# Operand transfers placed one by one in the planned order, and the second batch's projection in the first half of unit 0

## The edit

`FrontPlan` gets a list `to_issue` of transfers, each with a planned time, and puts each into the list of steps when the planned time of TensorE has reached it. The transfers of unit 1 and of unit 2 stand 1400 ns apart, the first 13000 ns (unit 1) or 5000 ns (unit 2) after the planned end of the last part that they read; those of a later unit stand 2400 ns apart. The plan lets the first pass of a unit begin 4000 ns after the unit's last transfer (9000 ns after each of unit 0's four sets). The second batch's projection falls due from the start of unit 0's scores to half of its score columns.

```diff
--- before.py
+++ after.py
@@ -135,7 +135,7 @@
 
 
     LAG, PE_LAG, ROWS_LAG = 80, 190, 3000
-    FIRST_X, NEXT_X = 6500, 1300
+    FIRST_X, NEXT_X, STORED = 6500, 1300, 5000
 
     def __init__(self):
         self.steps = []
@@ -153,7 +153,7 @@
         self.turned_ring, self.divided_ring, self.sums_at = {}, {}, 0
         self.banks, self.bank_at, self.ring_clear = list(SCORE_BANKS), {}, {}
         self.part, self.part_used = 0, [False] * PLACES
-        self.loads, self.fold_at, self.fold_ring = [], None, 0
+        self.to_issue, self.fold_at, self.fold_ring = [], None, 0
 
 
 
@@ -187,7 +187,7 @@
     def project_due(self):
 
         late = self.n_project - 4 * TPB
-        return late < 0 or self.score_columns > UNIT_COLUMNS * (0.1 + late / (4 * TPB))
+        return late < 0 or self.score_columns > UNIT_COLUMNS * 0.5 * late / (4 * TPB)
 
     def chunk_at(self):
         if self.n_chunk == len(self.chunks):
@@ -272,18 +272,29 @@
                 self.stored(step)
 
     def stored(self, step):
-        at = self.pool + 12000
+        at = self.pool + self.STORED
         if step.tile < TPB and step.m == 0:
-            self.steps.append(FirstOperands(step.tile, step.n))
-            self.operands_at[0, step.tile] = at
+            self.to_issue.append((at, FirstOperands(step.tile, step.n)))
         if (step.tile, step.m) == (TPB - 1, 0):
-            self.steps.append(Operands(1, 0, step.n, 0, LOADS))
-            for qt in range(QT):
-                self.operands_at[1, qt] = at + 28000
+            self.load_unit(1, at + 8000, 1400, 0, step.n)
         if (step.tile, step.m) == (TILES - 1, 1):
-            self.steps.append(Operands(2, 0, step.n, 0, LOADS))
-            for qt in range(QT):
-                self.operands_at[2, qt] = at + 28000
+            self.load_unit(2, at, 1400, 0, step.n)
+
+    def load_unit(self, u, at, every, scored, stored):
+
+        self.to_issue += [(at + n * every, Operands(u, scored, stored, n, 1)) for n in range(LOADS)]
+
+    def issue(self):
+
+        self.to_issue.sort(key=lambda entry: entry[0])
+        while self.to_issue and self.to_issue[0][0] <= self.pe:
+            step = self.to_issue.pop(0)[1]
+            self.steps.append(step)
+            if isinstance(step, FirstOperands):
+                self.operands_at[0, step.tile] = self.pe + 9000
+            elif step.first == LOADS - 1:
+                for qt in range(QT):
+                    self.operands_at[step.u, qt] = self.pe + 4000
 
     def chunk(self):
         u, qt, r, heads, c, width, per_bank, last = self.chunks[self.n_chunk]
@@ -340,8 +351,6 @@
         self.act = max(self.act, self.pe + self.PE_LAG) + width / 1.4 + 112
         self.exped_at[n] = self.act + self.LAG
         self.score_columns += width
-        if self.loads and n % 4 == 0:
-            self.steps.append(self.loads.pop(0))
         if not ends:
             return
         ready, selected = self.act + self.LAG, 0
@@ -354,9 +363,7 @@
         self.to_weigh.append((u, qt, kb, q0, at, self.part, self.n_score, selected, ready))
         if qt == QT - 1 and kb == BPB - 1:
             if u + 3 < len(UNITS):
-                self.loads = [Operands(u + 3, self.n_score, 0, n, 1) for n in range(LOADS)]
-                for qt in range(QT):
-                    self.operands_at[u + 3, qt] = self.pe
+                self.load_unit(u + 3, self.pe + 1000, 2400, self.n_score, 0)
             if u == GROUPS + 1:
                 self.steps.append(Residuals(self.divided_ring[GROUPS * QT - 1] + 1))
                 self.steps.append(FoldLoads(self.n_score))
@@ -416,6 +423,7 @@
         self.exped_at[-1] = self.free[slot]
 
     def step(self):
+        self.issue()
         if self.n_chunk == len(self.chunks) and not self.to_send and len(self.slots) == 2:
             self.end_first_pass()
         ready = {name: at for name, at in (("send", self.send_at()), ("divide", self.divide_at()), ("chunk", self.chunk_at()),
@@ -426,6 +434,9 @@
                 self.flush_middles(True)
                 if self.sums:
                     self.take_sums()
+                return True
+            if self.to_issue:
+                self.pe = max(self.pe, self.to_issue[0][0])
                 return True
             return False
         if self.middles and not self.project_due():
@@ -461,7 +472,7 @@
     while plan.step():
         pass
     plan.ring_at = plan.n_ring
-    assert not plan.loads and not plan.folds and plan.n_project == len(plan.projects)
+    assert not plan.to_issue and not plan.folds and plan.n_project == len(plan.projects)
     return plan
```

## The computation

```
def proj(w):
    return (x @ w).reshape(b, l, 16, 16).transpose(0, 2, 1, 3)
q, k, v = (proj(q_w), proj(k_w), proj(v_w))
scores = jnp.einsum('bhid,bhjd->bhij', q, k) / 4.0
scores = scores + alibi                      # -distance * slope of the head
scores = jnp.where(causal, scores, -jnp.inf)
attn = softmax(scores)
out = jnp.einsum('bhij,bhjd->bhid', attn, v)
...
return out @ o_w
```

## Baseline

| | before |
|---|---|
| median of 3 runs | 1617.67 us (1614.21 to 1618.12) |
| the profiled execution's own time | 1619.34 us |
| its span in the trace | 1616.9 us |
| PE (TensorE matmul) busy | 1421.3 us, 88% |
| DVE (VectorE) busy | 1075.9 us, 67% |
| ACT (ScalarE) busy | 854.5 us, 53% |
| mean granted TensorE clock | 0.946 of full speed |
| HBM read, written | 67.77 MB, 23.11 MB |

### Profiler output for the unedited kernel

The page is one execution under the profiler, slowest core; times in us unless marked ns, Lnnn a source line. Parts: engine busy times, 40 slices in busy tenths (PEclk is TensorE's granted clock), DMA queues, the critical chain, the costliest instruction groups (busy, mean ns, idle before and its releaser), DMA issues. The chain is left out here.

```text
span 1616.9 us, 43840 instructions
## 1 busy us (share of the span) xinstructions
PE 1421.3 (88%) x18356; PEld 858.1 (53%) x18356; DVE 1075.9 (67%) x1993; ACT 854.5 (53%) x1783; POOL 240.4 (15%) x380
## 2 busy tenths in 40 slices
PE   7719889939999999999999999799877739999998
PEld 4404344414444444444444445387655429999997
DVE  2317866618888888888888885165356836767676
ACT  2305547625776867767677685664335513333333
POOL 3201021201111211012110120000011531111111
PEclk9868999969999999999999999999888869999999
DMA  7490011590331503314040000263004154545452
GB/s 225 139 131 3 21 61 41 111 100 9 49 42 29 67 11 49 41 30 60 14 93 3 3 3 2 77 265 94 1 1 156 53 177 183 181 176 180 176 184 76
DMA packets 77823, 134.09 MB, mean 83 GB/s; under 512 B 12226, under 2 KB 64443, under 8 KB 72252
## 3 DMA queue, kind: packets, MB, share of 16 engines
q1 hardware_dynamic: 72412, 121.45, 29.9%
q0 software_dynamic: 3408, 8.43, 1.5%
q10 hardware_dynamic: 1808, 1.41, 0.3%
HBM read 67.77 MB, written 23.11 MB: 56 GB/s over the span
## 5 line engine op out<-in xcount | busy, mean ns | idle before, releaser
L1501 DVE TENSOR_REDUCE part_max<-pair 128x2 f32<-128x1024 f32 (+2 forms) x576 | 647.7, 1162 | 182.7 <-PE pair L965 122.8
L1323 ACT ACTIVATE big<-pair 128x512 f32<-128x512 f32 (+1 forms) x1120 | 566.2, 612 | 306.6 <-PE pair L992 304.4
L992 PE MATMUL pair<-big 128*32 128x512 bf16 (+3 forms) x5120 | 347.8, 353 | 63.7 <-DMA big<-max_t 62.0
L965 PE MATMUL pair<-big 128*32 128x512 bf16 (+3 forms) x5120 | 362.3, 354 | 28.3 <-DVE part_max L1501 23.4
L1014 PE MATMUL pair<-big 128*17 128x512 f32 (+3 forms) x2560 | 279.9, 528 | 2.1 <-issue 1.7
L992 PEld LDWEIGHTS pair<-big 128*32 128x32 bf16 x5120 | 126.4, 96 | 233.7 <-ACT big L1323 88.5
L965 PEld LDWEIGHTS pair<-big 128*32 128x32 bf16 x5120 | 135.6, 98 | 203.3 <-DVE part_max L1501 99.7
L1336 ACT ACTIVATE std<-moments,eps_col 128x1 f32<-128x1 f32 (+1 forms) x110 | 32.5, 295 | 264.6 <-DVE moments L1539 262.7
L1867 POOL TENSOR_SCALAR_AFFINE_SELECT big<-big 128x512 f32<-128x512 f32 x128 | 79.9, 635 | 543.0 <-ACT big L1323 542.9
L1231 PE MATMUL pair<-big,tok 128*128 128x128 f32 x1248 | 147.3, 277 | 2.5 <-DMA tok<-big 1.5
L1231 PEld LDWEIGHTS pair<-big,tok 128*128 128x128 f32 x1248 | 146.7, 193 | 5.1 <-DVE big L1767 3.1
(11 more groups left out here) (163 smaller groups left out, 1251.8 us busy)
## 6 DMA issues: line engine op xcount, KB each, us to landing
tok<-big SPq DMA_DIRECT2D x39, 1024.0 KB
big<-in_L_ffn_w SPq DMA_DIRECT2D x16, 1024.0 KB, 12.4
big<-split_dram SPq DMA_DIRECT2D x216, 64.0 KB, 5.2
split_dram<-big SPq DMA_DIRECT2D x32, 384.0 KB, 3.1
big<-split_dram SPq DMA_DIRECT2D x42, 256.0 KB, 7.6
big<-routed_dram SPq DMA_DIRECT2D x39, 129.0 KB, 2.1
tok<-in_L_attn_x SPq DMA_DIRECT2D x8, 512.0 KB, 9.3
big<-in_c_query_rows SPq DMA_DIRECT2D x8, 512.0 KB, 5.3
```

Of the source, the lines that this page charges most:

```text
L965: mm = pe.matmul(bank[q:q + STRIPE, o:o + w], m.q_op[slot][:, step.qt, h, step.r * P + q:step.r * P + q + STRIPE], m.k_op[slot][:, h, step ...
L992: mm = pe.matmul(m.bank[step.bank][k:k + STRIPE, n * w:(n + 1) * w], m.k_op[slot][:, h, step.kb * P + k:step.kb * P + k + STRIPE], m.q_op[ ...
L1323: act.activation(m.p_ring[:, step.place, step.heads[0]:step.heads[-1] + 1, step.at:step.at + w], m.bank[step.bank][:, 0:len(step.heads) * ...
L1501: dve.tensor_reduce(m.part_max[(step.u * QT + step.qt) % 2][:, step.r, step.heads[0]:step.heads[0] + n, step.c], banks[:, :, 0:w], X, ALU. ...
```

## Measured

Change in run time: -4.1%.

The changed kernel takes 1549.26 us (median of 4, 1548.35 to 1551.6) against 1616.68 us beside it: a ratio of 0.9587, 95% interval 0.957 to 0.9604, or 67.4 us less. The forecast was 1565 us within 1551 to 1589.

A forecast was written before the change was run, and what follows sets the result against it. TensorE sets the first attention's pace, except in two stretches of waiting for row maxima. 60.9 - 12 + 4, some 53 us, off 1617.7 gives about 1565 us, 8 times in 10 between 1551 and 1589.

The forecast's parts named there:

- Where the 60.9 us are lost: First attention: TensorE's second pass waits 60.9 us for row maxima queued behind 31 operand transfers; the change removes this wait.
- The 6.2 us: In a block of 31 operand transfers, a 64 KB transfer lands after 6.2 us, the maxima after 15.1.
- 12 us of waits that stay or arise: First attention: 12 us set against the gain, for bursts between stores and maxima and projection stores beside unit 1's loads.
- the other layers: Layers outside the first attention: they stay as they are.
- The clock, 4 us: TensorE's reduced clock after the stalls, 120 to 160 and 360 to 420 us: 7 us at most returns, 4 taken.
- The stated way to a slower kernel: Maxima delayed several us each, unit 1's first pass starved through unit 0's second half: about 1625 us; slower 0.04.
- the earlier projection only with filling time: Second batch's projection gives TensorE work, with unit 0's second pass, while transfers are spread over 43 planned us; no separate size.

## Review

### Why the prediction had the direction and missed the size

**What happened.** The kernel went from 1616.68 to 1549.26 us, 67.4 us less, chiefly because TensorE no longer waits for the row maxima: that wait fell from 62.0 to 0.6 us. Before, it came in two stretches of 31.8 and 29.1 us. In each, a set of three 4 KB transfers stood in SyncE's queue behind a block of operand transfers, 4.1 MB each with the unit's key rows.

**Where the 60.9 us are lost: right.** The prediction took this wait, read ahead of the second pass in the first 360 us, for the whole gain. The wait fell by 61.4 us over the kernel. It has two parts in the first stall: the maxima were ready at 83.8 us, were issued at 99.9 to 104.3 because SyncE was still issuing the block, and landed 14.9 to 18.3 us after that. With the maxima of units 0 and 1 alone moved to ScalarE's queue the same stall was 8.1 us. The 6.2 us that the prediction gave for a 64 KB transfer inside the block is a median over 60 to 125 us and has unit 0's transfers in it; from 80 to 120 us the median was 9.9 us. No term of the sum used it.

**"12 us of waits that stay or arise": the step that failed.** SyncE takes its steps in order and really waits only at stores and maxima, so the transfers between two waits leave together in a burst. That such bursts and the projection's stores would delay the maxima by some us each, 12 us in all, was a guess that no row of the kernel before stood behind. The runs showed some 3 us in its place: 0.6 us of waits for maxima, and 2.2 us more of other short waits than before. The maxima took a median of 1.8 us to land (4.0 at most) against up to 19.4 before. The bursts are there, but short: from 93 to 107 us ten operand transfers left behind a pair of stores, SyncE then stood still for over 7 us, and the last of the ten had landed at 107.2 us when the next maxima left at 107.3. Over 80 to 120 us the DMA engines were at 0.68 and not at 0.98. A cost of the guessed size belongs to a denser list. With the spacing halved from 1400 to 700 planned ns, 10.4 us of waits for maxima came back, with idle time that no semaphore ended, and the time was 1568.62 us; with no spacing at the same places 10.2 us and 1570.11 us. The prediction counted the transfers between waits and did not ask whether the pause behind them was longer than they take.

**What the miss is made of.** By the sum the kernel would lose 60.9 - 12 + 4 = 52.9 us; the profiled span lost 69.8, 16.9 more. The 12 us term is 10.3 of them (60.9 - 12 = 48.9 forecast, 61.4 - 2.2 = 59.2 measured), the busy time 4.1 (8.1 against the 4 forecast for the clock), and the idle time ahead of the projection, which the sum had not, 3.2; the other layers took 0.7 back.

**The clock, 4 us: too low.** The prediction halved the 7 us that the clocks of 0.86 and 0.97 in two windows allowed. TensorE was busy for 8.1 us less with the same matmuls of the first attention. While the granted clock stood at the lower of its two levels, half of full speed, TensorE was busy there for 37.0 us before and for 25.2 after; half of the difference, 5.9 us, is an estimate from these two figures of what the clock gave back. The windows agree in direction: 0.62 to 0.91 from 80 to 120 us, 0.86 to 0.97 from 120 to 160, 0.74 to 1.00 from 300 to 360.

**The stated way to a slower kernel did not come.** Unit 1's first pass was to starve behind transfers planned later. TensorE was busy 40.00 and 36.41 us of the 40 us windows from 160 and from 200, and in the whole first attention the profile shows no matmul that waited for a transfer from `split_dram`.

**Which half of the change did it: both, and nearly in sum.** The prediction credited the spacing with both stalls and the earlier projection only with filling time. The projection moved early, with both blocks as they were, gave 21 us (1595.44): it left the first stall at 32.1 us but ended the second, since unit 2's block then started at 267 us instead of 307, while the maxima behind it, of unit 1's first two tiles, were not yet needed. The placement and spacing with the projection late gave 46.5 us (1570.26). With the projection late, unit 2's transfers in a block and unit 1's placed and spaced, the kernel took 1589.22 us: the first stall went, the second stood at 29.5. That 21 and 46.5 add up to the 67.4 is chance, as the second stall is in both: either half ends it, only the placement of unit 1's transfers ends the first, and the last 20 us need both halves: with one of them missing, the two units' transfers or a block fill the DMA engines, and waits and stops return (with the projection late 6.8 us of waits for maxima, and 11.1 us of idle time ahead of the two passes' scores that no semaphore ended). The change also moves the transfers of unit 0 and of the later units; no run tells what that alone is worth.

### What to carry to other kernels

A small transfer that an engine waits for must not stand behind bulk transfers in the same queue: bulk that is needed only later should leave behind it, or with gaps. Count both prices, the issuing engine's (0.47 us a transfer here, 16 us for the block) and the landing's (15 to 19 us for 4 KB behind the block). The gaps are wide enough when the DMA engines drain before the next small transfer, here with 31 transfers in 43 planned us but not in 22. And ask when the held-up transfer is needed: unit 2's block cost 29 us or nothing, by the slack of the set that it hit.

### What the runs showed of the hardware

Another queue helps a small transfer, but only in part while the DMA engines are full. On ScalarE's queue the maxima that left as unit 1's block began landed after 6.8 to 10.3 us, and those beside unit 2's block after 12.5 to 14.9; behind the blocks on SyncE's queue it was 14.9 to 18.3 and 18.5 to 19.4, and over a whole kernel the median is 1.8. The Trainium skill (DMA: Bandwidth & Descriptors, "Issuing engines are not separate DMA queues") says that starting DMAs from several engines saves only the sequencer's time to initiate them. Here it saved more, and the measurement decides: in the first stall the issue had been 16.1 us late, and the wait fell by 23.7 us. The Trainium skill (DMA: Bandwidth & Descriptors, "Queues, rings and completion order") has each DMA engine take turns between the queues it has work for; the shorter landing agrees with that.

TensorE stopped for 2.4 to 7.5 us with no semaphore to end the stop in all six experiments, in or just behind stretches with dense operand transfers, and in the changed kernel never for over 1 us between 80 and 420 us. The kernel before has no such stop there either, but in its dense stretches TensorE was waiting for the maxima. The stop of the kernel with the earlier projection and both blocks lies in the middle of a piece (three of its eight matmuls at 289.92, five at 297.02) and has a transfer of instructions in it, in the window from 292 to 294 us:

```profile
q8 instruction: 1, 0.02, 5.9%
```

Packets of that kind lie inside the 7.5 us stop of the blocks at their new places and inside the 5.9 us stop of the maxima on their own queue too, each beginning some 3 to 4 us ahead of the stop's end. The other stops have the same mark. In the first attention of the eight traces TensorE has 24 stops of over 1 us that no semaphore ended, and each ends 1.2 to 2.0 us after the end of a packet of this queue, which has 146 or 147 packets a kernel, one in some 11 us. Short ones stand in the kernel before (1.65 us at 746) and in the changed one (1.4 us at 498 and 2.3 at 675) too. The Trainium skill (Runtime: NRT & Kernel Launch, "Instruction fetch mechanics") has each sequencer fetch its next 16 KiB of instructions by a DMA queue of its own, at a cost mostly hidden. The packets of 0.02 MB agree with the size. That this fetch is late behind full DMA engines fits the long stops; no run took it away by itself, so it stays an inference.
